# A two-layer vision tower: attention weights turned and folded ahead, and the S4 kernel built by other products

## The diff under test

The host hands the three weights over turned, heads and features on the partitions, with the bias row in place of the 64th and that row last, in one tensor with the output weights. GpSimd subtracts the last column from the others in two instructions. The queues are put in a new order, and the warming products behind the first four go. The 32 scaled copies of the S4 arguments on ScalarE become one outer product on VectorE, to which ScalarE's square and identity add the bias. All eight reciprocals run inside the loop. The S4 products take 32 columns of va or vb as weights (the 16 of a feature, and 16 that are not used) and the reciprocals as moving data; their rows are copied and turned back. Turned tokens are copied by group and no longer rotated by column: the keys read them one column to the left. Keys and values of the first group get banks of their own, and the first scores go ahead of the first group's values.

```diff
@@ sync
-            sp.dma_start(s4[:, :], t["s4"]).then_inc(s4_in, 16)
             sp.dma_start(tok[:, :], t["tok"]).then_inc(tok_in, 16)
-            for g in range(G):
+            sp.dma_start(wp[:, :, :], t["wp"]).then_inc(wp_in, 16)
+            sp.dma_start(xg[0], t["x"][0]).then_inc(x_in[0], 16)
+            sp.dma_start(rz[:, 0:12 * L + 256], t["qkvu"]).then_inc(qkv_in, 16)
+            for g in range(1, G):
                 sp.dma_start(xg[g], t["x"][g]).then_inc(x_in[g], 16)
@@ gpsimd
+            po.wait_ge(qkv_in, 16)
+            for a, b in ((0, 2), (2, 3)):
+                w = rz[:, 4 * L * a:4 * L * b].rearrange("p (j l) -> p j l", l=L)
+                po.tensor_tensor(w[:, :, 0:D - 1], w[:, :, 0:D - 1], w[:, :, D:L].broadcast_to([128, 4 * (b - a), D - 1]),
+                                 ALU.subtract).then_inc(fold_ok, 1)
             for g in range(2):
                 centre(g)
                 root(g, 1)
+            po.wait_ge(g_lin, 1)
...
-                if 1 <= p <= 8:
-                    po.wait_ge(g_recip, p)
-                    v = slice(4 * (p - 1), 4 * p)
+                if p in RECIP:
+                    q = RECIP.index(p)
+                    po.wait_ge(g_recip, q + 1)
+                    v = slice(4 * q, 4 * q + 4)
                     po.tensor_tensor(g_winv[:, v], g_w[:, v], g_inv[:, v], ALU.mult).then_inc(g_prod, 1)
@@ scalar
             sc.dma_start(c128[:, :], t["c128"]).then_inc(cst_in, 16)
-            sc.dma_start(rz[0:L, 0:1536], t["qkv"]).then_inc(qkv_in, 16)
-            sc.dma_start(wp[:, :, :], t["wp"]).then_inc(wp_in, 16)
-            sc.dma_start(wu[:, :, :], t["wu"]).then_inc(qkv_in, 16)
+            sc.dma_start(s4[:, :], t["s4"]).then_inc(s4_in, 16)
...
+                if attention:
+                    sc.wait_ge(ut_done, 2 * i + 2)
+                    for r in range(2):
+                        if i == 0:
+                            sc.copy(utf[D * r:D * r + D, 0:1], bank(0, 1, D, D))
+                        sc.copy(grp(ut, i)[D * r:D * r + D].rearrange("p (q b) l -> p q (b l)", q=2),
+                                ps[0:D, 0:2, 0:4 * L]).then_inc(ut_cp, 1)
...
-            for h in range(32):
-                m = sc.activation(g_w[:, h, :], ttab, ACT.Identity, bias=wl[:, 1:2], scale=gg[:, h:h + 1])
-            m.then_inc(g_lin, 1)
+            sc.wait_ge(g_turn, 1)
+            sc.activation(g_inv, g_winv, ACT.Square, bias=wl[:, 1:2]).then_inc(g_sq, 1)
             embedded(0)
-            sc.wait_ge(g_lin, 1)
-            sc.activation(g_inv, g_w, ACT.Square).then_inc(g_sq, 1)
+            sc.activation(g_w, g_winv, ACT.Identity, bias=wl[:, 1:2]).then_inc(g_lin, 1)
             embedded(1)
...
+                if p == 11:
+                    sc.wait_ge(kr_done, 1)
+                    sc.copy(kraw.rearrange("p (s l) -> p s l", s=2), ps[:, 0:2, 0:4 * L]).then_inc(kr_cp, 1)
@@ vector
+            ve.tensor_tensor(g_winv, ttab.unsqueeze(1).broadcast_to([128, 32, L]),
+                             gg[:, :].unsqueeze(2).broadcast_to([128, 32, L]), ALU.mult).then_inc(g_turn, 1)
+            ve.wait_ge(pos_done, 1)
+            ve.tensor_copy(posb[:, :], bank(7, D, NPOS)).then_inc(pos_cp, 1)
...
             mean(0)
             var(0)
+            kernel_rows()
+            scale(0)
             ve.wait_ge(mn_done, 1)
...
-            scale(0)
-            ve.wait_ge(g_sq, 1)
-            ve.tensor_scalar(g_inv, g_inv, wl[:, 2:3], None, ALU.add).then_inc(g_den, 1)
-            recips(2)
             tokens(1)
             mean(1)
             var(1)
-            recips(1)
+            ve.wait_ge(g_sq, 1)
+            ve.tensor_scalar(g_inv, g_inv, wl[:, 2:3], None, ALU.add).then_inc(g_den, 1)
             scale(1)
@@ tensor
-            keep_warm(4, 4)
-            pe.wait_ge(qkv_in, 32)
-            pe.wait_ge(pos_cp, 1)
-            for i in range(3):
-                for j in range(4):
-                    m = pe.matmul(bank(6 + i // 2, D, 128, 256 * (i % 2) + D * j), wqkv[i][:, 128 * j:128 * j + 128], fold,
-                                  start=True, stop=True)
-                if i:
-                    m.then_inc(wt_done, 1)
             pe.wait_ge(wp_in, 16)
-            keep_warm(4, 6)
             embed(0)
-            pe.wait_ge(wt_cp, 2)
+            turn_tokens(0)
+            pe.wait_ge(qkv_in, 16)
+            pe.wait_ge(fold_ok, 1)
...
-            turn_tokens(0)
             embed(1)
             turn_tokens(1)
+            prepare(0, 0)
             pe.wait_ge(mn_cp, 3)
-            for n in range(7):
-                prepare(0, n)
+            prepare(0, 1)
+            prepare(0, 2)
...
-            def roots(h0, h1):
-                for h in range(h0, h1):
-                    pe.matmul(bank(0, 16, L, 16 * h), g_inv[:, h, :], va[:, h].rearrange("p a c -> p (a c)"),
-                              start=True, stop=False)
-                    m = pe.matmul(bank(0, 16, L, 16 * h), g_winv[:, h, :], vb[:, h].rearrange("p a c -> p (a c)"),
-                                  start=False, stop=True)
-                return m
+            def roots():
+                for h in range(32):
+                    to = ps[32 * (h % 4):32 * (h % 4) + 32, h // 16, L * (h // 4 % 4):L * (h // 4 % 4) + L]
+                    pe.matmul(to, vaf[:, 16 * h:16 * h + 32], g_inv[:, h, :], start=True, stop=False)
+                    m = pe.matmul(to, vbf[:, 16 * h:16 * h + 32], g_winv[:, h, :], start=False, stop=True)
+                m.then_inc(kr_done, 1)
+            def turn_roots():
+                pe.wait_ge(kr_cp, 1)
+                for q in range(8):
+                    m = pe.transpose(bank(q // 4, 128, L, 128 * (q % 4)), kraw[:, L * q:L * q + L], ident)
+                m.then_inc(kk_done, 1)
...
             for p in range(PAIRS + 2):
                 if p < PAIRS:
                     scores(p)
+                if p == 0:
+                    for n in range(3, 7):
+                        prepare(0, n)
...
-                    roots(0, 11)
+                    roots()
                 if p == 12:
-                    roots(22, 32).then_inc(kk_done, 1)
+                    turn_roots()
...
-RECIP = (0, 1, 2, 3, 5)
+RECIP = (0, 2, 3, 5, 6, 7, 8, 9)
```

More of the change, by code:

```diff
@@ L46, in shape_constants @@
     tau = np.tan(np.pi * l / L)
-    c128 = np.zeros((128, 128 + L + 192), np.float32)
+    c128 = np.zeros((128, 128 + L + 128), np.float32)
     c128[:, :128] = np.eye(128)
@@ L131, in build @@
         b2e = rxt[:, 5184:5184 + NE * D].rearrange("p (e d) -> p e d", e=NE)
-        c128 = sb("c128_sb", [128, 128 + L + 192])
+        c128 = sb("c128_sb", [128, 128 + L + 128])
         ident, ttab, cmask = c128[:, 0:128], c128[:, 128:128 + L], c128[:, 128 + L:192 + L]
         ident2 = c128[:, 192 + L:256 + L]
-        fold = c128[0:L, 256 + L:]
         cl = sb("cl_sb", [L, 2 * KW + 1 + L])
@@ L148, in build @@
         bst = sb("bst", [L, 4 * G, GB, 6])
-        ut = sb("ut", [128, B, L])
+        utf = sb("utf", [128, 1 + B * L])
+        ut = utf[:, 1:].rearrange("p (b l) -> p b l", b=B)
+        utk = utf[:, 0:B * L].rearrange("p (b l) -> p b l", b=B)
         lsum, ldif, lsqd, lmean, lvs, lrs = (sb(n, [L, 4 * B, k]) for n, k in (
@@ L157, in build @@
         rr, posb = sb("rr", [L + 1, NPOS]), sb("posb", [NPOS, D])
[L159 to L162, removed]
+        wt = rz[:, 0:12 * L].rearrange("p (i j l) -> p i j l", i=3, j=NH // 2)
+        wu = rz[:, 12 * L:12 * L + 256].rearrange("p (h d) -> p h d", h=NH // 2)
         mm_ = sb("mm_", [128, 2, 2, D])
@@ L179, in build @@
         blank = rxt[0:SP, 5696:5696 + ZR * ROW].rearrange("p (c d) -> p c d", d=ROW)
-        va, vb = sb("va", [128, 32, 2, 8]), sb("vb", [128, 32, 2, 8])
+        vaf, vbf = sb("vaf", [128, 33 * 16]), sb("vbf", [128, 33 * 16])
+        va, vb = (v[:, 0:512].rearrange("p (h a c) -> p h a c", h=32, a=2) for v in (vaf, vbf))
+        kraw = rs[:, 0:8 * L]
         ks = rs[0:L, 4864:4864 + 8 * D].rearrange("p (c h) -> p c h", c=8)
@@ L213, in build @@
         set_v, set_p = sem("set_v"), sem("set_p")
-        wt_done, wt_cp, mn_done, mn_cp = sem("wt_done"), sem("wt_cp"), sem("mn_done"), sem("mn_cp")
+        fold_ok, mn_done, mn_cp = sem("fold_ok"), sem("mn_done"), sem("mn_cp")
         r_done, r_cp, pos_done, pos_cp = sem("r_done"), sem("r_cp"), sem("pos_done"), sem("pos_cp")
@@ L217, in build @@
         vstep = sem("vstep")
-        g_exp, g_lam, g_lin, g_sq, g_recip, g_prod = (sem(n) for n in (
-            "g_exp", "g_lam", "g_lin", "g_sq", "g_recip", "g_prod"))
+        g_exp, g_lam, g_turn, g_lin, g_sq, g_recip, g_prod = (sem(n) for n in (
+            "g_exp", "g_lam", "g_turn", "g_lin", "g_sq", "g_recip", "g_prod"))
         mk_ok, one_ok = sem("mk_ok"), sem("one_ok")
-        g_den, vab_ok, kk_done, kk_cp, at_ok, kx_done, kx_ok = (sem(n) for n in (
-            "g_den", "vab_ok", "kk_done", "kk_cp", "at_ok", "kx_done", "kx_ok"))
```

(92 more changed lines are left out.)

7 lines of the change are left out of this document (removed).

## The program it belongs to

```python
q = (x @ Wq + bq).reshape(b, t, h, e)      # k, v alike; e = 64, h = 8
scores = einsum('bihe,bjhe->bhij', q, k) / sqrt(e)      # j < i alone, row 0 is 0
out = einsum('bhij,bjhe->bihe', softmax(scores), v).reshape(b, t, h * e) @ Wu + bu
...
step = exp(log_step)                                    # one for each of 64 features
g = (2.0 / step)[:, None] * ((1 - omega) / (1 + omega))[None, :]
r = 1.0 / (g[:, :, None] - lam[None, None, :])          # 64 features x 65 roots x 64 states
k00, k01, k10, k11 = sums over the states of (a0 b0, a0 b1, a1 b0, a1 b1) * r
at_roots = c * (k00 - k01 * k10 / (1 + k11))            # then an inverse FFT: the S4 kernel
```

## Baseline

| | before |
|---|---|
| median of three runs | 321.03 us (313.05 to 321.45) |
| the profiled execution, its own time | 315.51 us |
| its span | 313.7 us |
| TensorE, matmul busy | 217.6 us, 69% |
| TensorE, weight load busy | 137.6 us, 44% |
| VectorE busy | 194.9 us, 62% |
| ScalarE busy | 112.3 us, 36% |
| GpSimd busy | 127.2 us, 41% |
| mean granted clock of TensorE | 0.752 |

### Profiler output for the unedited kernel

One profiled execution on the slowest core, in us unless ns is written; L12 is line 12 of the kernel. 1 busy time (PEld: TensorE's weight loads), 2 busy tenths in 40 slices (PEclk: granted clock), 3 DMA queues, 4 the chain that ended last, 5 costly groups with the idle time before them and its releaser, 6 DMA issues.

```text
span 313.7 us, 4638 instructions
## 1 busy us (share of the span) xinstructions
PE 217.6 (69%) x1641; PEld 137.6 (44%) x1641; DVE 194.9 (62%) x567; ACT 112.3 (36%) x253; POOL 127.2 (41%) x122
## 2 busy tenths in 40 slices
PE   5399367893977889988999899785175102698700
PEld 3296212242533358946555345375164102476600
DVE  0711891559699579068796936989985800089930
ACT  1852223442165561123486565350333100232000
POOL 4000330034565684023331901580570677027773
PEclk9959755598798996555699999995555555999755
DMA  7992000000000000020000196900400111600000
GB/s 244 421 393 77 2 0 0 2 0 2 0 0 2 1 3 2 2 86 0 2 1 1 39 99 88 211 16 2 70 0 3 34 50 35 177 4 9 21 19 14
DMA packets 16170, 16.73 MB, mean 53 GB/s; under 512 B 12051, under 2 KB 14870, under 8 KB 15569
## 3 DMA queue, kind: packets, MB, share of 16 engines
q1 hardware_dynamic: 14261, 14.07, 17.7%
q0 software_dynamic: 1376, 1.43, 1.6%
q10 hardware_dynamic: 510, 0.92, 1.0%
HBM read 12.01 MB, written 4.77 MB: 53 GB/s over the span
## 4 chain that ended last, share of the span: by engine, by line
PE 37%; DVE 26%; POOL 13%; issue 11%; DMA 6%; ACT 4%; POOLq 1%; ACTq 0%; SPq 0%; DVEq 0%
DMA rz<-in_wu 4%; DVE bst L652 4%; POOL expert_slots L427 4%; PE ps L1111 3%; PE ps L1139 3%; PE ps L1247 3%; POOL lrs L351 3%; PE ps L1259 3%; PE ps L1224 3%; POOL out L441 3%; PE ps L1236 3%; DVE rv L935 2%; PE ps L1270 2%; DVE lsqd L662 2%; PE ps L1334 2%
## 5 line engine op out<-in xcount | busy, mean ns | idle before, releaser
L344 POOL TENSOR_TENSOR uu<-hh,lmean 65x512 f32<-65x512 f32 x14 | 14.7, 1053 | 79.2 <-DVE lmean L655 68.0
L358 POOL TENSOR_TENSOR rx<-rxt,rc 128x512 f32<-128x512 f32 x16 | 18.4, 1151 | 51.3 <-DVE rc L815 51.3
L1100 PE MATMUL ps<-c_sb 128*128 128x256 f32 x64 | 20.4, 484 | 19.5 <-DMA expert_slots<-rx,ixs 15.9
L441 POOL DMA_INDIRECT out<-rv x24 | 23.1, 962 | 20.2 <-DVE rv L1082 14.1
L351 POOL TENSOR_TENSOR lrs<-lvs,expo 65x8 f32<-65x8 f32 (+1 forms) x15 | 27.6, 1842 | 6.9 <-DVE lvs L664 6.9
L804 DVE TENSOR_REDUCE mx<-ps 128x8 f32<-128x512 f32 x16 | 10.9, 682 | 24.6 <-PE ps L1224 24.3
L1100 PEld LDWEIGHTS ps<-c_sb 128*128 128x128 f32 x64 | 15.5, 250 | 22.6 <-issue 16.1
L427 POOL DMA_INDIRECT expert_slots<-rx,ixs x16 | 15.9, 991 | 13.8 <-DVE ixs L1060 9.3
L1259 PE MATMUL ps<-ut,rs 128*128 128x390 f32 (+1 forms) x40 | 19.6, 572 | 0.0
L499 ACT COPY rxt<-ps 128x512 f32<-128x512 f32 x16 | 9.4, 588 | 26.8 <-PE ps L1236 26.8
L1089 DVE TENSOR_SCALAR rz<-ps 128x336 f32<-128x336 f32 x8 | 4.0, 501 | 23.2 <-PE ps L1451 23.2
(11 more groups left out here) (213 smaller groups left out, 515.9 us busy)
## 6 DMA issues: line engine op xcount, KB each, us to landing
rx<-in_x SPq DMA_DIRECT2D x3, 1536.0 KB, 12.5
rxt<-in_x SPq DMA_DIRECT2D x1, 1536.0 KB, 19.2
expert_slots<-rxt SPq DMA_DIRECT2D x8, 170.6 KB, 17.6
kernel_windows<-kx SPq DMA_DIRECT2D x1, 1024.0 KB, 13.0
rxt<-kernel_windows SPq DMA_DIRECT2D x1, 1024.0 KB
rv<-expert_slots SPq DMA_DIRECT2D x3, 341.2 KB, 5.5
rs<-in_ffn SPq DMA_DIRECT2D x1, 640.0 KB
rx<-in_w SPq DMA_DIRECT2D x1, 520.0 KB
```

What stands on the lines that cost most here:

```text
L358: po.tensor_tensor(pp[p % 2].rearrange("p (h j) -> p h j", h=NH), sx[p % 3].rearrange("p (h j) -> p h j", h=NH), rc[:, p % 3].unsqueeze(2) ...
L441: po.indirect_dma_start(out=tokens_out, out_offset=bass.IndirectOffsetOnAxis(ap=row, axis=0), in_=xb[0:SP, k, D:2 * D], in_offset=None, bo ...
L1100: pe.matmul(bank(b, 256), ident, c128[:, 0:256], start=True, stop=True)
```

## Forecast, written ahead of the run

The kernel was taken to wait at its start for its queue, then folding and warming products, with VectorE nearly full in the loop. The terms -20 + 5 - 5 - 2 = -22 from 321 gave 299 us, range 287 to 311.

## Timing with the edit

The kernel now needs 9.0% less time.

The change makes the kernel about 9% faster: the measured ratio is 0.9096 with a 95% interval of 0.8942 to 0.925. The medians, 283.24 us against 318.91 us beside it, are 11% apart, and the spans of the two profiled executions 10%.

A forecast was written before the change was run, and what follows sets the result against it.

The forecast's parts named there:

- The start: Up to the second group's turn: no wait for weights, fold or warming; turn at 32 to 34 instead of 53.94, about 20 us less.
- The estimate of 8.5 us for the data: Start: the first group needs about 2.1 MB, which at 333 GB/s is here at some 8.5 us.
- the first normed group: Start: VectorE's outer product and parameter chain end near 13 us; mean, variance, root and scaling put this at 19 to 20 us.
- The loop, 3 us more: In the loop: about 5 us more for reciprocals on busy VectorE, 1 to 2 us less for fewer copies of turned tokens.
- three reciprocals moved into the loop: In the loop: three of 1.755 us each come in where VectorE is busy 23.27 of 27 us, about 5 us more.
- fewer copies: In the loop: fewer copies of turned tokens give 1 to 2 us.
- The S4 products, 5 us less: S4 products, 64 at 0.22 us: 32 weight columns, four column groups side by side, 5 us less net of new turn and copy.
- Behind the loop nothing changes: After the loop: no change in time.
- The way to no gain: Loop's first part: without warming products the clock stays at half, 25 us more, about 323 us; within 2% was given 0.06.

## Afterwards

### Why the prediction was right in direction and too small

**The main cause.** TensorE no longer turns and folds attention weights ahead of the first group's embedding, and the first group's keys and values no longer wait for one another's copies: the turn (transposition) of the second group's normed tokens comes 18.2 us earlier, 35.76 instead of 53.94 us. The second cause is the S4 products, 8 us, with 3 us in the pairs behind them. Together they are 29 of the 32.3 us.

**The start: right, and nearly the right size.** The prediction said that the first embedding waits for attention weights and their folding on TensorE, and that without them the second group's turn comes about 20 us earlier, at 32 to 34 us. In the kernel before, the fold started at 15.49 us, when the last weights had landed, and the embedding at 25.50, though its own data were there at about 11.4; in the changed one it starts at 11.09. With the fold's products and the warming products put back on TensorE alone the kernel took 288.0 to 289.9 us, against 282.1 to 283.3. The estimate of 8.5 us for the data was too early (the pixels landed at 10.95), and the embedding ran at 1.2 GHz in 5.40 us, where it had taken 2.74 at 2.4 GHz before. So the first normed group came at 24.1 us, where 19 to 20 had been forecast.

**What inside the start did it.** The prediction named the queue and the fold. Four things were tried singly. The fold and warming cost 6 us. The order of the first group's keys, values and scores is worth 5 to 9 us: with the old order alone put back the kernel took 287.9 and 291.6 us. In a trace of that kernel, of 293.25 us, the stretch between the first two groups' turns was 17.2 us instead of 11.6, 3.4 of the difference by TensorE's lower clock and 2 by waiting. The order of the transfers is worth nothing (282.8 to 285.8 us with the old one), and the outer product in place of 32 scaled copies shows nothing either (281.7 to 285.1 us with the copies). The 4.1 us by which the fold of before waited for the output weights behind the others (15.49 against 11.35 us, when the fold's products were put back in the changed kernel) are read from the traces alone; no run isolates them.

**The loop, 3 us more: priced too high on one side and too low on the other.** The prediction took VectorE, busy 23.27 of 27 us, for a nearly full engine and charged 5 us for three reciprocals moved into the loop; 1 to 2 us were to come back by fewer copies. From pair 2 to pair 10 the loop took 43.0 us before and 43.6 after, with four more reciprocals in it, 7 us of VectorE's work. VectorE's busy time there rose from 34.13 to 39.38 us, so most of that work went into time in which it had stood idle. With the reciprocals put back ahead of the loop this stretch took 40.1 us, and pair 10 came at the same time: so four reciprocals cost about 3.5 us in the loop, half their length, and what they cost ahead of it was about as much. The kernel then took 285.4 and 285.9 us, but the 2 us more arose behind pair 10 at a lower clock. The other 2.9 us, from 43.0 to 40.1 with equally many reciprocals in the stretch, are gained by the rest of the change; that the fewer copies did it was not tried. The mean clock in that stretch was 0.94, against 0.89 in both others, so part of either figure can be the clock's.

**The S4 products, 5 us less: right mechanism, half the size.** 11.9 us of products became 2.0 us and 1.0 us of turns, which moved pair 11 forward by 8 us against pair 10; and behind them the clock stayed higher (0.84 instead of 0.53 from pair 11 to pair 16), and these pairs took 3 us less. With the old products alone put back the kernel took 293.3 and 293.8 us, 10 us more, and the clock was low again. The prediction priced the products at 0.22 us each, 14 us in all (a third of them ran at 0.12 us), and kept only 5 of it, which leaves 9 us for the new products, turn and copy, where TensorE needed 3. And it didn't see that the clock of the pairs behind hung on them.

**Behind the loop nothing changes: right.** From the first layer of the MLPs to the end it is 163.4 us before (150.3 to 313.7) and 163.3 us after (118.1 to 281.4).

**The way to no gain: it fell.** The prediction's rival was a clock at half through the loop's first part, as the warming products go. The granted clock was 0.86, 0.83 and 0.95 there. Against the kernel before only the first embedding paid, 2.7 us.

**The sum.** Forecast was -22 us from 321, to 299. Measured is -32.3 us of span, and 283.24 us median, 4 us under the low end of the range; by the ratio, 0.9096 of 321 us, it would be 292, inside it. Up to pair 2 the kernel gained 21.6 us where 20 was forecast; from there to pair 10 it lost 0.6 where 3 was; from pair 10 on it gained 11 where 5 was. So 6 of the 10 us missing are the S4 products and the clock behind them, 2.4 the loop, 1.6 the start. Another 5.5 us of the distance to 299 is the base: the traced execution of the kernel before took 315.5 us, not 321.

The Trainium skill, "TensorEngine Tiling (Array Packing)", section Performance Considerations, lists "4× column tiling" for a stationary side (the weights) of 32 columns. The trace agrees with four tiles at work: each of the 128 instructions lasts 0.22 us, and the 64 products take 2.0 us, 0.031 us each, where before, at the upper clock, one started every 0.12 us. The factor of 3.8 is not that of the tiles alone, as the weights went from 65 columns to 32 and the moving columns from 16 to 65.

### What to carry to other kernels

Look at what stands between the landing of the first data and the first product that needs it: weight preparation there can go to the host or to an idle engine, and a semaphore shared by several transfers waits for the last of them, needed or not. A row of products with few moving columns and wide weights can be worth turning round, with the narrow side as weights in 32 columns, even if the result must be turned back: here 3 us took the place of 11.9. And a work item added to an engine that is 86% busy isn't charged at its full length (here about half): compare the pace of the loop between the same two events, or move the item and measure.

### What the runs showed of the hardware

TensorE's clock fell while TensorE was busy without a gap. In the kernel before it was 1.00 from 117.1 to 120 us, while the first S4 products followed one another (2.90 of 2.90 us busy), then 0.52 from 119.9 to 132.3 us (12.40 of 12.40 us busy) and 0.53 up to pair 16. With the old S4 products put back in the changed kernel it was 0.50 over 16 us without a gap. With the products turned round it was 1.00 over the same 16 us (11.61 us busy). Being busy nearly all the time doesn't by itself make it fall: in the first layer of the MLPs 28.26 of 30 us busy went with 0.95. What lowers it is left open. The Trainium skill, "TensorE: Matmul & The Clock Gate", section Part 1, has it that "the default state is throttled, and activity releases the throttle". In the 16 us without a gap activity did not release it, and the measurement decides.

The order in which transfers were issued on two queues didn't change when the first embedding could start: 11.09 us with its weights and pixels second and third on one queue, 11.19 us with its weights third on the other.
